# Later turns, earlier query masks, bf16 output weights and reordered loads in a two-layer recurrent network

## What was changed

In the first MLP the turn of result i-1 is issued behind product i, and ScalarE's copies with it; before, the turn of result i-2 stood ahead of product i. In the first attention the state copies and the state mask move from the end of one tile's list to the next tile's, behind the copy and the mask of the queries. The output weights of the second attention come from the host in bf16, and the norm weight is applied to the turned activations and no longer to the weights; the chunks are regrouped so that one norm column serves each copy. Loads at the starts of stages change their order: large ones wait for small ones, and some waits for small loads move behind work that does not need them. In the projection GpSimd's history copy is issued one block ahead.

```diff
@@ weights (host)
-    w["l1_wo"] = ...(wo.reshape(16, 128, 1024)...)
+    w["l1_wo"] = ...(wo.reshape(16, 128, 1024)...).astype(BF16NP)
@@ emit_l0attn, scalar
                 eng.activation(qkT[c % 2][:], Xb[:, 0:640], AF.Copy).then_inc(ac_qt.sem, 1)
+            if 1 <= c < NT:
+                eng.wait_ge(pe_s.sem, pe_s.at(c))
+                if c > 1:
+                    eng.wait_ge(pe_o.sem, pe_o.at(4 * (c - 1)))
+                d = Ss[c % 2]
+                eng.activation(d[:, 0:455], St[0][:, 0:455], AF.Copy, scale=wcol[:, 0:1])
+                eng.activation(d[:, 455:910], St[1][:, 0:455], AF.Copy, scale=wcol[:, 0:1])
+                eng.activation(d[:, 910:1040], St[2][:, 0:130], AF.Copy, scale=wcol[:, 0:1]).then_inc(ac_s.sem, 1)
             if a < NT:
...
                 wcopy(o, 1)
-            if 0 <= c < NT - 1:
-                (the same three copies, for tile c + 1)
@@ emit_l0attn, vector
                 inst.then_inc(dv_qx.sem, 1)
+            if 1 <= c < NT:
+                eng.wait_ge(ac_s.sem, ac_s.at(c))
+                eng.tensor_tensor(S8[c % 2]..., St[2][:, 130:390]..., mask8..., ALU.mult).then_inc(dv_s8.sem, 1)
             if n + 1 < NT:
                 center(n + 1)
...
                 divide(c, 3)
-            if 0 <= c < NT - 1:
-                (the same mask, for tile c + 1)
@@ emit_moe, sync
         eng.dma_start(b2[:], W["l0_b2"]).then_inc(l_c.sem, 16)
+        eng.wait_ge(l_w[1].sem, l_w[1].at(32))
         xload(1)
...
             if 4 <= s < 8:
+                eng.wait_ge(pe_a.sem, pe_a.at(4 * (s - 1)))
                 sload(s - 4)
+            if s == 12:
+                eng.dma_start(pb[:, 0:8192], W["l1_wq"]).then_inc(nxt_w.sem, 16)
@@ emit_moe, scalar
+        eng.wait_ge(l_c.sem, l_c.at(64))
         for s in range(1, 3):
             wload(s)
-        eng.dma_start(pb[:, 0:8192], W["l1_wq"]).then_inc(nxt_w.sem, 16)
-        eng.wait_ge(l_c.sem, l_c.at(64))
@@ emit_l1proj, tensor
-        eng.wait_ge(l_c.sem, l_c.at(80))
         for S in range(NB + 40):
             w, s = divmod(S, 32)
+            if S == 2:
+                eng.wait_ge(l_c.sem, l_c.at(80))
@@ emit_l1wo, sync
+            if c == 0:
+                for i in range(4):
+                    eng.wait_ge(l_f[i].sem, l_f[i].at(16))
             if n < NT:
@@ emit_l1wo, tensor
-                    kc = 8 * r + i
+                    kc = 2 * i + r
                     inst = nc.tensor.transpose(Xb[r]..., og[c % 3][:, 128 * kc:128 * (kc + 1)], identb[:])
...
-                    if c == 0 and h == 0 and kc % 2 == 0:
-                        eng.wait_ge(dv_w.sem, dv_w.at(kc + 2))
+                    if c == 0 and h == 0 and kc % 4 == 0:
+                        eng.wait_ge(l_f[kc // 4].sem, l_f[kc // 4].at(16))
@@ emit_l1wo, scalar
-        for i in range(8):
-            if i >= 4:
-                eng.wait_ge(dv_w.sem, dv_w.at(2 * (i - 4) + 2))
-            eng.dma_start(wf[i % 4][:], W["l1_wo"][:, 2048 * i:2048 * (i + 1)]).then_inc(l_f[i % 4].sem, 16)
+        for i in range(4):
+            eng.dma_start(wo[:, 4096 * i:4096 * (i + 1)], W["l1_wo"]...).then_inc(l_f[i].sem, 16)
+        eng.wait_ge(l_n.sem, l_n.at(16))
...
-                eng.activation(oT[c % 2][:, 0:1024], Xb[0][:], AF.Copy).then_inc(ac_t.sem, 1)
+                eng.activation(oT[c % 2][:, 0:1024], Xb[0][:], AF.Copy, scale=onw[:, 0:1]).then_inc(ac_t.sem, 1)
@@ emit_l1wo, vector
-        (16 multiplications of wf by onw into wo, each counted on dv_w)
...
-                eng.tensor_copy(oT[c % 2][:, 1024:2048], Xb[1][:]).then_inc(dv_t.sem, 1)
+                eng.tensor_scalar(oT[c % 2][:, 1024:2048], Xb[1][:], onw[:, 1:2], None, ALU.mult).then_inc(dv_t.sem, 1)
@@ emit_ffn_attn, sync
+        eng.wait_ge(l_w[1].sem, l_w[1].at(16))
         ffn_load(eng, xT[1], xn_t, 1, l_x[1].sem)
@@ emit_ffn_mlp, tensor
-                if not last and w > 0 and pc < 2:
-                    turned(8 * w - 2 + pc)
+                if not last and w > 0 and pc == 0:
+                    turned(8 * w - 1)
...
-                    if not last and i >= 8 * w + 2:
-                        turned(i - 2)
                     (product i)
                     inst.then_inc(pe_y.sem, 1)
+                    if not last and i >= 8 * w + 1:
+                        turned(i - 1)
@@ emit_ffn_mlp, scalar
             eng.activation(gl[i % 2][:], xo[i % 2][:], AF.Copy).then_inc(ac_b.sem, 1)
-            if i % 8 >= 2:
-                expand(i - 2)
+            if i % 8 >= 1:
+                expand(i - 1)
@@ emit_ffn_mlp, vector and gpsimd
-        eng.wait_ge(l_c.sem, l_c.at(48))
...
         for q in range(4):
             center(q)          # on gpsimd: root(q)
+        eng.wait_ge(l_c.sem, l_c.at(48))
```

More of the change, by code:

```diff
@@ L94, in prep_weights @@
     wo = np.asarray(ins["L1_attn_Wo"], np.float32)
-    w["l1_wo"] = np.ascontiguousarray(wo.reshape(16, 128, 1024).transpose(1, 0, 2).reshape(128, 16 * 1024))
+    w["l1_wo"] = np.ascontiguousarray(wo.reshape(16, 128, 1024).transpose(1, 0, 2).reshape(128, 16 * 1024)).astype(BF16NP)
     w["l1_onw"] = np.ascontiguousarray(np.asarray(ins["L1_attn_o_norm_w"], np.float32).reshape(2, 128).T)
@@ L775, in _ @@
                 inst.then_inc(dv_qx.sem, 1)
+            if 1 <= c < NT:
+                eng.wait_ge(ac_s.sem, ac_s.at(c))
+                eng.tensor_tensor(S8[c % 2][:].rearrange("p (g x) -> p g x", g=4),
+                                  St[2][:, 130:390].rearrange("p (one x) -> p one x", one=1).broadcast_to([128, 4, 260]),
+                                  mask8[:].rearrange("p (g x) -> p g x", g=4), ALU.mult).then_inc(dv_s8.sem, 1)
             if n + 1 < NT:
@@ L2212, in _, with head @@
         eng.wait_ge(dv_0.sem, dv_0.at(1))
-        for bb in range(NB):
+        def head(bb):
             m = bb % 32
-            x = raw[bb % 3]
             if bb >= 3:
@@ L2220, in _ @@
                 eng.wait_ge(po_h.sem, po_h.at(bb - 31))
-            eng.tensor_copy(x[:, 0:3], hist[:, 3 * m:3 * m + 3]).then_inc(po_0.sem, 1)
+            eng.tensor_copy(raw[bb % 3][:, 0:3], hist[:, 3 * m:3 * m + 3]).then_inc(po_0.sem, 1)
+        head(0)
+        for bb in range(NB):
+            m = bb % 32
+            x = raw[bb % 3]
+            if bb + 1 < NB:
+                head(bb + 1)
             eng.wait_ge(ac_raw.sem, ac_raw.at(bb + 1))
@@ L2246, in emit_l1wo @@
     wo = sb("wo", 16 * 1024, BF16)
-    wf = [sb(f"wf{i}", 2048) for i in range(4)]
     onw = sb("onw", 2)
@@ L2261, in emit_l1wo @@
     st_s = [pool.take() for _ in range(2)]
-    pe_t, pe_y, ac_t, ac_y, dv_w, dv_t, dv_y = (pool.take() for _ in range(7))
+    pe_t, pe_y, ac_t, ac_y, dv_t, dv_y = (pool.take() for _ in range(6))
     @b.blk.sync
@@ L2311, in _ @@
                 for kc in range(16):
-                    if c == 0 and h == 0 and kc % 2 == 0:
-                        eng.wait_ge(dv_w.sem, dv_w.at(kc + 2))
-                    inst = nc.tensor.matmul(y[:], oT[c % 2][:, 128 * kc:128 * (kc + 1)],
+                    if c == 0 and h == 0 and kc % 4 == 0:
+                        eng.wait_ge(l_f[kc // 4].sem, l_f[kc // 4].at(16))
+                    x0 = 1024 * (kc % 2) + 128 * (kc // 2)
+                    inst = nc.tensor.matmul(y[:], oT[c % 2][:, x0:x0 + 128],
                                             wo[:, 1024 * kc + 512 * h:1024 * kc + 512 * (h + 1)],
@@ L2321, in _ @@
         eng.wait_ge(l_o[0].sem, l_o[0].at(16))
-        for i in range(8):
-            if i >= 4:
-                eng.wait_ge(dv_w.sem, dv_w.at(2 * (i - 4) + 2))
-            eng.dma_start(wf[i % 4][:], W["l1_wo"][:, 2048 * i:2048 * (i + 1)]).then_inc(l_f[i % 4].sem, 16)
+        for i in range(4):
+            eng.dma_start(wo[:, 4096 * i:4096 * (i + 1)], W["l1_wo"][:, 4096 * i:4096 * (i + 1)]).then_inc(l_f[i].sem, 16)
+        eng.wait_ge(l_n.sem, l_n.at(16))
         for c in range(NT + 1):
@@ L2341, in _ @@
         eng.wait_ge(l_n.sem, l_n.at(16))
[L2342 to L2347, removed]
         for c in range(NT + 1):
@@ L2370, in emit_l1wo @@
     swq.give_back([(s_zrow, 48)])
-    pool.give_back([(l_n, 16), (s_zero, 1)] + [(x, 32) for x in l_f] + [(l_o[i], 16 * len(range(i, NT, 3))) for i in range(3)]
+    pool.give_back([(l_n, 16), (s_zero, 1)] + [(x, 16) for x in l_f] + [(l_o[i], 16 * len(range(i, NT, 3))) for i in range(3)]
                    + [(x, 16 * (NT // 2)) for x in st_s]
-                   + [(pe_t, 2 * NT), (pe_y, 2 * NT), (ac_t, NT), (ac_y, NT), (dv_w, 16), (dv_t, NT), (dv_y, NT)])
+                   + [(pe_t, 2 * NT), (pe_y, 2 * NT), (ac_t, NT), (ac_y, NT), (dv_t, NT), (dv_y, NT)])
     b.barrier()
@@ L3067, in _ @@
                     inst.then_inc(pe_y.sem, 1)
+                    if not last and i >= 8 * w + 1:
+                        turned(i - 1)
         if not last:
-            turned(NQ - 2)
             turned(NQ - 1)
@@ L3099, in _ @@
                     eng.wait_ge(dv_g.sem, dv_g.at(k - 1))
-                if not last and w > 0 and pc < 2:
```

(4 more changed lines are left out.)

## The program it belongs to

```python
# layer 0, per sequence x [4096, 1024]
q, k, v = heads(h @ Wq) * 16**-0.5, heads(h @ Wk), heads(h @ Wv)  # 16 heads, 16 features, values of 64
# per chunk: o = (phi(q) S + (q k^T)^2 masked v) / (phi(q) z + row sum + 1e-5); S += phi(k)^T v
s0  = o @ Wo
moe = sum over top-2 of 8 experts of w_e * (gelu(h @ W1[e] + b1[e]) @ W2[e] + b2[e])
# layer 1: gated delta rule with short convolutions, 8 heads, 128 x 256 states
out = out * rsqrt(mean(out**2) + 1e-5) * o_norm_w * silu(x @ Wg)
s1  = out.reshape(T, 2048) @ Wo
# then twice: local attention (window 512), and a gated MLP with token shift
x = x + attention(x @ wqkv) @ wo
h = layernorm(shift(x)) @ w1 + b1
a, g = split(h)                     # 2730 wide, padded here to 22 * 128
x = x + (a * gelu(g)) @ w2 + b2
```

## Where the time went without the edit

| what | value |
|---|---|
| time, median of 3 runs | 7339.57 us (7310.92 to 7717.24) |
| the profiled execution's own time | 7330.68 us |
| its span, slowest core | 7329.2 us |
| TensorE busy | 6147.8 us, 84% |
| VectorE busy | 3721.1 us, 51% |
| ScalarE busy | 2817.7 us, 38% |
| GpSimd busy | 1800.5 us, 25% |
| mean granted clock of the slowest core | 0.944 |

### Its profile

How to read it: one execution, slowest core, us unless ns; L and a number is a source line. 1 busy time by engine, 2 the same in 40 slices (tenths; PEclk the granted TensorE clock), 3 DMA queues, 4 the chain that set the end, 5 groups by cost and what they waited for, 6 DMA issues and landing times.

```text
span 7329.2 us, 138409 instructions; the slowest of 8 cores (7273.4 to 7329.2 us)
## 1 busy us (share of the span) xinstructions
PE 6147.8 (84%) x45562; PEld 3204.8 (44%) x46141; DVE 3721.1 (51%) x6759; ACT 2817.7 (38%) x5470; POOL 1800.5 (25%) x2254
## 2 busy tenths in 40 slices
PE   5777799996888886998886877698998777799998
PEld 3444344443333334776673434343444334344444
DVE  4454356566777775776672165422222255343443
ACT  3455222223666663555552156311111156311111
POOL 2333011111111113555551044200001144121212
PEclk9888899998999998999997999899999899899999
DMA  2211444446121213334334422512112222532222
GB/s 92 71 59 53 154 151 154 163 154 212 66 74 65 74 58 122 100 113 108 93 91 133 144 84 93 186 46 65 60 48 62 77 81 93 179 98 75 98 75 81
DMA packets 366382, 734.07 MB, mean 100 GB/s; under 512 B 96064, under 2 KB 203712, under 8 KB 349312
## 3 DMA queue, kind: packets, MB, share of 16 engines
q1 hardware_dynamic: 344128, 571.29, 23.8%
q10 hardware_dynamic: 16416, 136.32, 5.3%
q0 software_dynamic: 5152, 17.57, 0.7%
HBM read 489.40 MB, written 235.67 MB: 99 GB/s over the span
## 4 chain that ended last, share of the span: by engine, by line
PE 65%; DVE 11%; issue 10%; ACT 7%; DMA 5%; POOL 1%; SPq 1%; DVEq 1%; ACTq 0%; another core or an unknown queue 0%; POOLq 0%; PEldq 0%
PE fm_A L3039 8%; PE fm_G L3047 8%; PE fm_Y L3064 6%; PE m_A L1052 6%; PE m_Y L1086 6%; PE p_R L2004 5%; PE w_Y L2314 3%; PE c_W L1519 3%; PE p_R L2013 2%; ACT fa_P L2666 2%; PE a_R L490 2%; PE fa_R L2571 2%; PE c_P L1587 2%; PE c_R L1523 1%; DVE fa_red L2750 1%
## 5 line engine op out<-in xcount | busy, mean ns | idle before, releaser
L3153 DVE SCALAR_TENSOR_TENSOR fm_mid<-fm_A,fm_b,fm_gl 128x512 bf16<-128x512 f32 x352 | 263.8, 750 | 771.8 <-ACT fm_gl L3102 767.0
L3064 PE MATMUL fm_Y<-fm_w,fm_mid 128*128 128x512 bf16 x2747 | 650.4, 394 | 4.4 <-issue 0.9
L3102 ACT ACTIVATE fm_gl<-fm_G,fm_b 128x512 bf16<-128x512 f32 x352 | 241.8, 687 | 942.0 <-PE fm_G L3047 941.9
L1260 DVE SCALAR_TENSOR_TENSOR m_acc<-m_Y,m_wt,m_acc 128x512 f32<-128x512 f32 x512 | 383.0, 751 | 372.9 <-PE m_Y L1086 305.8
L3039 PE MATMUL fm_A<-fm_hT,fm_w 128*128 128x512 bf16 x2022 | 480.9, 379 | 15.2 <-DVE fm_mid L3153 13.9
L3047 PE MATMUL fm_G<-fm_hT,fm_w 128*128 128x512 bf16 x1994 | 479.2, 379 | 2.8
L3064 PEld LDWEIGHTS fm_Y<-fm_w,fm_mid 128*128 128x128 bf16 x2816 | 279.3, 101 | 330.5 <-issue 46.1
L1146 ACT ACTIVATE m_h<-m_A,m_b 128x512 bf16<-128x512 f32 (+3 forms) x280 | 181.9, 650 | 475.1 <-PE m_A L1052 472.8
L3169 DVE TENSOR_TENSOR fm_xo<-fm_Y,fm_ur 128x512 f32<-128x512 f32 x128 | 88.5, 691 | 498.4 <-PE fm_Y L3064 437.2
L2666 ACT ACTIVATE fa_P<-fa_S,fa_bnd 128x1024 bf16<-128x1024 f32 (+3 forms) x312 | 323.1, 1078 | 5.8 <-PE fa_S L2553 5.5
L3183 POOL TENSOR_TENSOR fm_rs<-fm_ve,fm_half 128x1 f32<-128x1 f32 x64 | 35.1, 548 | 1145.8 <-DVE fm_ve L3128 1145.8
(11 more groups left out here) (361 smaller groups left out, 13861.7 us busy)
## 6 DMA issues: line engine op xcount, KB each, us to landing
m_w<-l_w ACTq DMA_DIRECT2D x52, 1024.0 KB, 7.0
f_xattp<-fa_xr SPq DMA_DIRECT2D x64, 512.0 KB, 3.0
fm_hx<-f_xattp SPq DMA_DIRECT2D x128, 256.0 KB, 3.4
fm_ur<-f_xattp SPq DMA_DIRECT2D x64, 512.0 KB, 5.4
g_pa<-l_w ACTq DMA_DIRECT2D x26, 1024.0 KB, 7.3
a_xin<-x SPq DMA_DIRECT2D x32, 512.0 KB, 4.4
s<-a_s0t SPq DMA_DIRECT2D x32, 512.0 KB, 3.2
m_xt<-x SPq DMA_DIRECT2D x32, 512.0 KB, 4.2
```

What stands on the lines that cost most here:

```text
L1260: eng.scalar_tensor_tensor(a[:, hs], Yb[k % 4][:], wt[:, 8 * t + e:8 * t + e + 1], a[:, hs], ALU.mult, ALU.add).then_inc(dv_y.sem, 1)
L3064: inst = nc.tensor.matmul(Yb[i % 2][:], mid[:, 512 * pc + 128 * j:512 * pc + 128 * (j + 1)], w2[:, 1024 * pc + 512 * hf:1024 * pc + 512 * ...
L3102: eng.activation(gl[k % 2][:], Gb[k % 2][:], AF.Gelu, bias=b1[:, 22 + pc:23 + pc]).then_inc(ac_g.sem, 1)
L3153: eng.scalar_tensor_tensor(mid[:, 512 * pc:512 * (pc + 1)], Ab[k % 2][:], b1[:, pc:pc + 1], gl[k % 2][:], ALU.add, ALU.mult).then_inc(dv_g ...
```

## Forecast, written ahead of the run

TensorE, busy 84% of the span, was taken to bound the kernel, with the gain in its waits and low-clock products. 7339.6 - 113 (first MLP) - 100 (first attention) - 40 (stage starts) = 7087, stated as 7090 us; range 7030 to 7180 us.

## Measured

The edit saved 3.9% of the run time.

The changed kernel took 7038.10 us (median of 4 runs, 7000.93 to 7089.93), against 7327.19 us for the kernel before (4 runs). The ratio is 0.9605, 95% interval 0.9538 to 0.9671: 3.3 to 4.6% faster. The profiled execution took 7000.93 us, with a span of 6999.4 us.

A forecast was written before the change was run, and what follows sets the result against it.

The forecast's parts named there:

- First MLP: First MLP: 89 us of TensorE's 93.8 us wait for the turn's copy goes, plus 24 us of clock; together 113 us.
- The clock's term: First MLP, down products run slowly after waits: some 15 pieces of the chain, 1.6 us each, 24 us.
- The reason given for it: First MLP: with each turn behind the next product, its copy has a whole product (4.75 us) of time; 89 us.
- First attention: First attention: 75 us from the masked queries' wait, 25 us from the output copy's wait and the clock; together 100 us.
- The wait for the masked queries: First attention: 75 us of TensorE's 84.6 us wait goes, as state copies and state mask come after the queries.
- the clock and the wait for the output copy together: First attention: the 28.8 us output-copy wait moves with the queries' chain and the clock stays high longer; 25 us, an estimate.
- Stage starts: Starts of mixture, projection, output stage and last two layers: small loads no longer wait behind large ones, output weights shrink; 40 us.
- The mixture: Start of the mixture of experts: its small load waited 15.25 us behind large ones; 10 us counted.
- The projection's start: Start of the projection: its small load waited 17.24 us behind large ones; 8 us counted, as TensorE then meets large weights.
- The output stage: Second attention's output weights (17.29 us for the first half) become half the bytes and lose a conversion; 12 us.
- The four starts in the last two layers: Four stage starts in the last two layers, with loads reordered: 10 us together.
- The way to the other side: First attention's wait only changes name, starts move to the next large load; about 7227 us; chance of within 2%: 0.10.

## Looking back

### Why the prediction was right, and which of its sizes were off

The forecast was 7090 us, with a range of 7030 to 7180 us; the median was 7038.10 us, near the range's lower end, and the shortest execution, 7000.93 us, lies below it. The forecast took 253 us off; the medians of the runs differ by 289 us and those of the cores' spans in the two traces by 311 us. The direction and the two main places were right. Most terms were too small, so the forecast of the gain came out low; inside the first attention two errors partly cancelled, and that is luck.

- **The main cause.** About 252 of 311 us (medians of the cores' spans, 7304.2 to 6993.2 us) lie in two stages: the first MLP, 1081.1 to 952.6 us, and the first attention, 702.5 to 578.9 us. With only the turns of the first MLP and the two moves of the first attention changed, the median span of the cores fell by 248 us on one chip, from 7286.3 to 7038.4 us. In both stages a list that is worked in order held a ready copy behind one that still waited: in the MLP ScalarE's copy of a turn behind its copy of the newest result, in the attention ScalarE's copy of the queries behind those of the state, and VectorE's mask of the queries behind that of the state. TensorE then stood still for about 2 to 3 us, once in a tile or a result, and ran products behind many of these stops at the low clock level.
- **First MLP, forecast 113 us, measured 128.5 us.** The forecast took 89 us of the 93.8 us wait for the turn's copy, and 24 us of clock. The wait fell to 3.6 us, that is by 90 us, as forecast. The clock's term was too small: TensorE's busy time in the stage fell from 974.8 to 936.9 us, 38 us, where the forecast had counted 24 us, 1.6 us for each of some 15 products. On the same core of the kernel before 18 of the 40 down products behind a stop of 2.2 us or more took 6.4 to 6.6 us, where the others took 4.7 to 4.9 us; these are about 31 us.
- **The reason given for it was only half right.** The prediction said that a turn behind the next product leaves its copy a whole product of time. That is so: in the changed kernel the copy runs during the product. But the prediction did not say what had held the copy up, and the move is not needed. With the turns left where they were, and ScalarE's copy of the turn only put ahead of its copy of the newest result, the MLP took 948.4 us, 4 us less than with the full change. What cost was the order of ScalarE's list; moving the turn is one way around it.
- **First attention, forecast 100 us, measured 123.6 us.** Two sizes were off, in opposite directions. The wait for the masked queries fell by 54 us (84.6 to 30.8 us), not by 75: the copy of the turned queries and their mask still lie between the turn and the scores, and about 1 us of waiting is left in each tile. And the clock and the wait for the output copy together were put at 25 us: that wait hardly moved (28.8 to 25.7 us), so it hardly hangs on the queries' chain, while TensorE's busy time fell from 541.0 to 480.1 us, 61 us. The wait for the copied queries (16.8 us before, under 3 us after) was not in the sum. The granted clock of the stage rose from 0.87 to 0.98. The Trainium skill, "TensorE: Matmul & The Clock Gate", Part 1, "What's actually happening", says that the array has two levels, 1.2 and 2.4 GHz; by that rule a product that moves to the high level takes less time with no instruction changed, and the trace agrees: 618 ns fell to 422 ns for the same projection.
- **That both engines' lists had to change was seen.** The prediction named ScalarE's state copies and VectorE's state mask together. Moved alone, the state copies gave 0.6 us and the state mask 27.3 us.
- **Stage starts, forecast 40 us, measured about 56 us by the stages.** The mixture was right (11 us for 10): its small load took 15.2 us to land before and 4.0 us after. The projection's start gained 19 us, not 8, but 9 us came back within the stage: TensorE now meets the gate weights and waits for them, 8.0 us, where it had waited 26.0 us once for the last small load. The output stage gained 21 us, not 12. Behind its first turns TensorE had stood still 23.2 and 9.9 us before the first output product; now its waits there are 4.0 and 3.4 us. The forecast had counted one load and a conversion. It left out what stood ahead of the first two copies of the activations: ScalarE's first copy came behind all eight loads of the weights, half of which had to wait for a buffer that a conversion frees, and VectorE's behind all sixteen conversions. The four starts in the last two layers gave 13 us, for a forecast of 10.
- **What is not of the change.** The core of the second attention, which no edit touches, was 8 us shorter by its median; from its first product to the last that writes the same tile it took from 1022 to 1067 us on the cores of the kernel before, so its difference is within what it varies.
- **The way to the other side** (the wait changes its name, and the MLP's gain stands alone) did not happen: the wait for the output copy fell by 3 us, and that for the divided results rose only from 12.4 to 15.8 us.

The waits at the starts, before (projection, output stage):

```profile
PE p_R L2004 <- DMA p_wab<-l_wab: 26.0, 1, 26.0
...
PE w_X L2297 <- ACT w_oT L2331: 23.2, 1, 23.2
PE w_X L2297 <- DMA w_og<-a_og: 16.7, 1, 16.7
PE w_X L2297 <- DVE w_oT L2353: 9.9, 1, 9.9
```

What stood ahead of the two copies that the output stage waited for, in the kernel before:

```profile
3903.08 22.57 ACTq L2325 DMA_DIRECT2D w_wf<-l_wo  x8
...
3927.03 1.02 ACT L2331 ACTIVATE w_oT<-w_X 128x1024 bf16<-128x1024 bf16 x1
...
3936.90 1.42 DVE L2346 TENSOR_SCALAR w_wo<-w_wf,w_onw 128x1024 bf16<-128x1024 f32 x2 [1.62 <-DMA w_wf<-l_wo]
3938.24 0.68 DVE L2353 COPY w_oT<-w_X 128x1024 bf16<-128x1024 bf16 x1
```

And the waits in the changed kernel:

```profile
PE p_R L2017 <- DMA p_wg<-l_wg: 8.0, 1, 8.0
...
PE w_X L2309 <- DMA w_og<-a_og: 18.0, 1, 18.0
PE w_X L2309 <- ACT w_oT L2343: 4.0, 1, 4.0
PE w_Y L2327 <- DMA w_wo<-l_wo: 3.4, 3, 2.1
```

Open: how the 56 us of the starts (10.7 + 19.5 - 8.6 + 21.2 + 5.7 + 7.7) divide among the reordered loads, the output weights in bf16 and GpSimd's history copy, which were not run one by one. By whole spans the rest of the change is known only roughly, because untouched stages vary by about 10 us and the figures come from different sets of executions: 311 - 248 is 63 us, and the cores of the kernel with the two main parts alone (7035.5 us) lie 42 us above those of the full change (6993.2 us).

### What to carry to other kernels

When TensorE waits for a copy that takes 0.6 us, look at what stands ahead of that copy in its engine's list: with one exchange of two lines, a copy that was long ready ran during the product, and 133 us of a 1081 us stage went. When two chains cross on two engines, let the urgent one pass on both; moved on one engine alone the work that stood ahead gave 0.6 or 27 us, on both 124 us. And when pricing a wait of 2 us or more before a run of products, compare the same product behind the wait and away from it in the profile: here the clock gave back 38 us beside 90 us of waits in one stage, and 61 us of 124 in the other.

### What the runs showed of the hardware that was not expected

- In the first attention of the kernel before TensorE stood still for 1.9 to 3.6 us before the scores and again for about 1 us soon after, in each tile of about 22 us. The queries' and keys' projection behind these stops ran low in all 32 tiles: its median product took 631 ns, against 379 ns for the values' projection of the same tile, and the stage's granted clock was 0.87. In the changed kernel, with about 1 us at each place, it ran low in 7 of 32 tiles. In the first MLP stops of 2.19 us were followed by down products of 6.60 us in some cases and of 4.91 us in others, so the fall did not follow each such stop.
- The untouched core of the second attention varied by up to 45 us from core to core in one execution (1022 to 1067 us), and once took 1109 us on one core, in the run with only ScalarE's half of the attention's move; its waits for no visible releaser were 16.0 us before the products of its costliest line on the slowest core of before, and 5.5 us after. What causes them, no run here shows.
